# Two source tiles in one VectorE operation: paired maximum and add in a five-layer graph network

### What is the reference?

```python
def _sage_pool_layer(x, src, dst, ...):            # twice
    m = relu(x[src] @ W_pool + b_pool)
    agg = segment_max(m, dst, num_segments=N_NODES)
    return x @ W_self + agg @ W_neigh + bias

for i in range(3):                                  # _L1_gnn_ref
    agg = segment_sum(x[src] * edge_atten, dst, num_segments=n)
    h = (agg + x) @ W1[i] + b1[i]
    ...                                             # batch norm, relu, second matmul, relu
```

### What was edited?

In the maximum layers one operation takes the four banks of two source tiles and a doubled accumulator. It waits for both tiles, and the folds of both follow it. In the sum layers the multiply stays as it was, one for each tile; the add takes two tiles at once, after the multiply of the next even tile. The products and copied weights have six places instead of three, and these lie in the half of the ring buffer that holds the codes in layer 0.

```diff
-        prod = [scr[:, (2 + i) * BLOCK:(3 + i) * BLOCK] for i in range(3)]
+        prod = [ring_f[:, RING * CHUNK // 4 + i * BLOCK:RING * CHUNK // 4 + (i + 1) * BLOCK] for i in range(PRODS)]
+        acc_pair = scr[:, 0:2 * BLOCK]
+        prod_pair = [ring_f[:, RING * CHUNK // 4 + i * BLOCK:RING * CHUNK // 4 + (i + 2) * BLOCK] for i in range(0, PRODS, 2)]
...
-                    if hi >= 5:
-                        sc.wait_ge(tile_added, turn * (NT - 2) + ((k - MAX_PASSES) * BLOCKS * (NT - 2) + hi - 4 + BUMP))
-                    to, at = acc[hi] if hi < 2 else prod[hi % 3], 4 * (hi % 2) + 2
+                    if hi >= PRODS + 2:
+
+                        pair_end = hi - hi % 2 - PRODS + 2
+                        sc.wait_ge(tile_added, turn * (NT - 2) + ((k - MAX_PASSES) * BLOCKS * (NT - 2) + pair_end - 2 + BUMP))
+                    to, at = acc[hi] if hi < 2 else prod[hi % PRODS], 4 * (hi % 2) + 2
...
+                    at = 4 * (c % 2)
+                    v.wait_ge(tile_ps, turn * NT + (k * BLOCKS * NT + 2 * c + 2 + BUMP))
+                    if c:
+                        v.wait_ge(tile_done, turn * NT + (k * BLOCKS * NT + 2 * c + BUMP))
+                    if ahead:
+                        await_codes(*ahead)
+                    to, of = quarters(acc_pair), psum[:, at:at + 4, 0:HALF_BLOCK]
+                    if c == 0:
+                        v.tensor_scalar(to, of, 0.0, None, ALU.max).then_inc(tile_done, 2)
+                    else:
+                        v.tensor_tensor(to, of, to, ALU.max).then_inc(tile_done, 2)
+                    if ahead:
+                        expand_chunk(*ahead)
                     for hi in (2 * c, 2 * c + 1):
-                        at = 2 * (hi % 4)
-                        v.wait_ge(tile_ps, turn * NT + (k * BLOCKS * NT + hi + 1 + BUMP))
-                        if hi >= 2:
-                            v.wait_ge(tile_done, turn * NT + (k * BLOCKS * NT + hi - 1 + BUMP))
...
-                            v.tensor_tensor(to, of, to, ALU.max).then_inc(tile_done, 1)
...
                         fold_steps(k, turn, hi)
...
-                def add_tile(hi):
-                    v.wait_ge(tile_done, turn * NT + (done + hi + 1))
-                    if hi >= 4:
-                        v.wait_ge(tile_added, turn * (NT - 2) + (added + hi - 3))
-                    v.tensor_tensor(acc[hi % 2], acc[hi % 2], prod[hi % 3], ALU.add).then_inc(tile_added, 1)
+
+                def add_pair(c):
+                    v.wait_ge(tile_done, turn * NT + (done + 2 * c + 2))
+                    if c >= 2:
+                        v.wait_ge(tile_added, turn * (NT - 2) + (added + 2 * c - 2))
+                    v.tensor_tensor(acc_pair, acc_pair, prod_pair[c % (PRODS // 2)], ALU.add).then_inc(tile_added, 2)
...
-                        if hi >= 3:
-                            add_tile(hi - 1)
+                        if hi % 2 == 0 and c >= 2:
+                            add_pair(c - 1)
...
-                add_tile(NT - 1)
+                add_pair(CHUNKS - 1)
```

More of the change, by code:

```diff
@@ L56 @@
 W_TILES = 7
+PRODS = 6
 W_CHUNKS = NT // W_TILES
@@ L1286, in halves, with quarters @@
                 return ap.rearrange("p (h n) -> p h n", h=2)
+            def quarters(ap):
+                return ap.rearrange("p (h n) -> p h n", h=4)
             def await_codes(turn, c):
@@ L1317, in max_block @@
                         ahead = (turn + 1, c + AHEAD - CHUNKS)
-                    for hi in (2 * c, 2 * c + 1):
-                        at = 2 * (hi % 4)
-                        v.wait_ge(tile_ps, turn * NT + (k * BLOCKS * NT + hi + 1 + BUMP))
-                        if hi >= 2:
-                            v.wait_ge(tile_done, turn * NT + (k * BLOCKS * NT + hi - 1 + BUMP))
[L1323 to L1328, removed]
-                            v.tensor_tensor(to, of, to, ALU.max).then_inc(tile_done, 1)
-                        if ahead and hi % 2 == 0:
-                            expand_chunk(*ahead)
+                    at = 4 * (c % 2)
[11 more added lines that the diff above has]
+                        expand_chunk(*ahead)
+                    for hi in (2 * c, 2 * c + 1):
                         fold_steps(k, turn, hi)
@@ L1350, in sum_block @@
                         v.wait_ge(tile_ps, turn * NT + (k * BLOCKS * NT + hi + 1 + BUMP))
-                        to = halves(acc[hi] if hi < 2 else prod[hi % 3])
+                        to = halves(acc[hi] if hi < 2 else prod[hi % PRODS])
                         v.wait_ge(w_copied, turn * NT + ((k - MAX_PASSES) * BLOCKS * NT + hi + 1 + BUMP))
                         v.tensor_tensor(to, psum[:, at:at + 2, 0:HALF_BLOCK], to, ALU.mult).then_inc(tile_done, 1)
-                        if hi >= 3:
-                            add_tile(hi - 1)
+                        if hi % 2 == 0 and c >= 2:
+                            add_pair(c - 1)
                         if hi == 0:
```

### Where does the old version spend its time?

One profiled execution on the slowest core, in us unless ns is written; L12 is line 12 of the kernel. 1 busy time (PEld: TensorE's weight loads), 2 busy tenths in 40 slices (PEclk: granted clock), 3 DMA queues, 4 the chain that ended last, 5 costly groups with the idle time before them and its releaser, 6 DMA issues.

```text
span 10042.5 us, 188603 instructions
## 1 busy us (share of the span) xinstructions
PE 5967.4 (59%) x57703; PEld 3583.4 (36%) x57703; DVE 8824.6 (88%) x17837; ACT 3429.9 (34%) x3765; POOL 6551.2 (65%) x5174
## 2 busy tenths in 40 slices
PE   1000222255555658888677777777777777777777
PEld 0000111133333334555444444444444444444444
DVE  7499999977777767878899999989999998999998
ACT  0000222366666640000233333333333334333333
POOL 2731777544444427777488877758888856888884
PEclk8555555588888889889899999999999999999999
DMA  4200111299999978888455555536555544555554
GB/s 137 58 22 14 12 12 12 58 308 309 307 310 311 319 238 182 209 196 192 149 132 134 135 133 133 132 106 135 137 134 134 133 117 120 139 133 135 132 135 116
DMA packets 756528, 1496.17 MB, mean 149 GB/s; under 512 B 305229, under 2 KB 318984, under 8 KB 754588
## 3 DMA queue, kind: packets, MB, share of 16 engines
q1 hardware_dynamic: 492441, 1030.82, 31.0%
q0 software_dynamic: 169648, 174.14, 18.2%
q10 hardware_dynamic: 93268, 277.07, 6.9%
HBM read 1159.71 MB, written 321.78 MB: 148 GB/s over the span
## 4 chain that ended last, share of the span: by engine, by line
DVE 44%; PE 21%; issue 15%; DMA 14%; POOL 2%; ACT 2%; DVEq 1%; SPq 0%; ACTq 0%
PE psum L1705 15%; DVE scr L1353 10%; DVE ring L1221 10%; DMA ring<-codes 10%; DVE scr L1344 9%; DVE state L1272 5%; PE psum L1716 4%; DMA ring<-dense 3%; DVE ring L1297 2%; ACT ring L866 1%; DVE node L1149 1%; POOL rows L651 1%; POOL ring L638 1%; DVE node L1184 1%; DMA ring<-in_dst,agg_t 1%
## 5 line engine op out<-in xcount | busy, mean ns | idle before, releaser
L651 POOL DMA_INDIRECT rows<-table,idx_list x3640 | 4867.8, 1337 | 2149.9 <-issue 1069.6
L1705 PE MATMUL psum<-ring,parts 128*64 128x448 fp8e4 x41160 | 4676.7, 369 | 2289.7 <-DVE scr L1353 1312.4
L1705 PEld LDWEIGHTS psum<-ring,parts 128*64 128x64 bf16 x41160 | 2632.5, 113 | 4321.4 <-issue 3595.6
L881 ACT COPY scr<-psum 128x896 f32<-128x896 f32 x2058 | 1861.3, 905 | 2938.1 <-PE psum L1716 2850.6
L1353 DVE TENSOR_TENSOR scr<-psum,scr 128x896 f32<-128x896 f32 x2058 | 2237.7, 1087 | 162.4 <-ACT scr L881 111.6
L1344 DVE TENSOR_TENSOR scr<-scr 128x896 f32<-128x896 f32 x2016 | 2188.6, 1086 | 0.0
L1329 DVE TENSOR_TENSOR scr<-psum,scr 128x896 f32<-128x896 f32 x1344 | 1457.5, 1084 | 542.0 <-DMA ring<-codes 383.6
L866 ACT CAST ring<-ring 128x1792 fp8e4<-128x1792 bf16 x686 | 1122.1, 1683 | 568.2 <-DVE ring L1297 565.4
L1716 PE MATMUL psum<-w_ring,w_pick 128*64 128x448 bf16 x8232 | 1196.9, 358 | 0.0
L1272 DVE SCALAR_TENSOR_TENSOR state<-state,same_st,rows 128x64 f32<-128x64 f32 x3640 | 1027.8, 282 | 57.0 <-DMA rows<-table,idx_list 35.9
L646 POOL DMA_INDIRECT weight_list<-ell_w_d,scr x728 | 699.3, 961 | 457.8 <-issue 240.4
(11 more groups left out here) (201 smaller groups left out, 2515.9 us busy)
## 6 DMA issues: line engine op xcount, KB each, us to landing
ring<-dense SPq DMA_DIRECT2D x1372, 448.0 KB
ring<-codes SPq DMA_DIRECT2D x686, 448.0 KB
dense<-ring ACTq DMA_DIRECT2D x343, 448.0 KB, 6.8
list_sums<-state ACTq DMA_DIRECT2D x280, 416.0 KB
rows<-table,idx_list POOLq DMA_INDIRECT x3640
w_ring<-codes SPq DMA_DIRECT2D x882, 24.5 KB
table<-node SPq DMA_DIRECT2D x60, 256.0 KB, 3.0
weight_list<-ell_w_d,scr POOLq DMA_INDIRECT x728
```

The lines of the kernel that those rows point to most:

```text
L651: pool.indirect_dma_start(out=rows[:, s, i, :], out_offset=None, in_=table, in_offset=bass.IndirectOffsetOnAxis(ap=at, axis=0)).then_inc(g ...
L881: sc.copy(to.rearrange("p (h n) -> p h n", h=2), psum[:, at:at + 2, 0:HALF_BLOCK]).then_inc(w_copied, 1)
L1705: last = pe.matmul(bank[at + half][h * D:(h + 1) * D, 0:HALF_BLOCK], part[:, tile], of, start=n == 0, stop=n == 2)
```

### How long did it take before?

| what | value |
|---|---|
| median time of the runs | 10022.4 us |
| profiled execution: time / span | 10044.3 us / 10042.5 us |
| VectorE (DVE) busy | 8824.6 us, 88% |
| TensorE (PE) busy | 5967.4 us, 59% |
| GpSimd (POOL) busy | 6551.2 us, 65% |
| ScalarE (ACT) busy | 3429.9 us, 34% |
| L1329, maximum, 896 elements | x1344, mean 1084 ns |
| L1353, multiply, 896 elements | x2058, mean 1087 ns; idle before it 162.4 us in all |
| L1344, add, 896 elements | x2016, mean 1086 ns |
| L1254, weighing of gathered rows, 832 elements | mean 1021 ns |
| DMA share, 3000 to 3300 us (layer 0) | 0.98 |
| VectorE busy, 3000 to 3300 us (layer 0) | 227.91 us |
| L651, a gather on GpSimd at 4103 us (layer 1) | 0.94 us, 0.30 us before the next |
| L1272 beginning to L1329 beginning at 4104 us | 0.19 us |

### Did it help?

About level: a run takes 0.27% more time than it did.

The changed kernel takes 10048.48 us (median of 10 runs, 10041.0 to 10060.0) against 10020.67 us for the kernel before in the same comparison (10 runs, 10016.43 to 10030.8). The ratio is 1.0027, 95% interval 1.0018 to 1.0035: about 28 us slower. The profiled execution has a span of 10058.2 us against 10042.5 us.

The account below looks back on a forecast made before the run. Transfers were taken to bound the first maximum layer, GpSimd's gathers the second, VectorE the sum layers, with the TensorE and ScalarE chain limiting their gain. Nothing in the maximum layers and -30 us in the sum layers gave 9992 us, range 9925 to 10045.

Parts of the forecast that it names:

- Transfers hold the pace of the first maximum layer: First maximum layer: the 16 DMA engines are 98% busy, so VectorE's order was claimed to hardly matter.
- the gathers on GpSimd cover VectorE's loss: Second maximum layer: gathers fill 289 of 300 us, hiding VectorE's 0.05 us loss per pair; nothing, at most +20 us.
- The sum layers gain 30 us: Sum layers: about 0.03 us a pair remains of 0.09; 1029 pairs give -30 us.
- the chain through TensorE and ScalarE: Sum layers: from an odd multiply to the odd one two pairs on, 8.72 us, 4.36 us a pair.
- The way to a slower kernel: Sum layers: TensorE's second tile costs 1.7 us, +51 us; second layer +20 us; 10093 us; chance of slower 0.16.
- The fixed cost of an operation: Sum layers: about 0.09 us of each 1.00 us operation is fixed; one operation fewer gives 4.30 us a pair.

### Why was the prediction wrong?

The forecast was 9992 us, faster, from a gain of 30 us in the sum layers and nothing lost elsewhere. The kernel is 28 us slower. The differences below are taken from the ratios to the kernel before, since the kernels were timed on different occasions. By these ratios the three places measured +50 us (layer 0), +26 us (layer 1) and -49 us (sum layers). The main cause is layer 0: with the paired maximum the expansion of the loaded codes runs later, behind the maximum of two tiles instead of one. Delaying the expansion alone, with no paired maximum and no adjacent folds, cost 58 us (10020.65 us, ratio 1.0009, against 0.9951 with the paired add alone); putting it ahead of the paired maximum made the changed kernel 81 us faster (9952.03 us, ratio 0.9946).

- **"Transfers hold the pace of the first maximum layer, so VectorE's order hardly matters."** This is the step that failed. The 98% share of the DMA engines was read as a fixed limit. But a load starts only when ScalarE has narrowed an earlier chunk, which waits for VectorE's expansion, which waits for a load. A busy share says that some packet was under way, not that the rate could not change: 303 GB/s before, 297 with the pair, 298 with only the expansion delayed, 315 with the expansion first, at shares of 0.96 to 0.99. A block of layer 0 took 244.0 us before and 250.9 after; 250.1 with only the expansion delayed; 235.6 with it first.
- **"In the second maximum layer the gathers on GpSimd cover VectorE's loss: nothing, at most 20 us."** The loss itself was forecast well: 0.05 us a pair, measured 0.06 (2.45 us a pair after, 2.39 before), from two adjacent folds that hold VectorE for 0.51 us (0.56 at times) where apart they take 0.38. It was not covered. A gather waits until a fold has freed the place for its row; these waits grew from 24 to 48 us while the rest of the layer stayed at 1119 to 1120 us. With the pair kept in layer 1 alone the kernel took 9981.09 us, 26 us more than without any pair (ratio 0.9977 against 0.9951, intervals that just touch; the traces give 23 us). When the second fold of each pair did not wait for the first, the middle one of the pairs took 2.38 us instead of 2.46, and the changed kernel got 54 us faster (9982.46 us), about half in each maximum layer by the traces.
- **"The sum layers gain 30 us, since the uneven multiplies bring the chain through TensorE and ScalarE to 4.36 us a pair, where VectorE alone would need 4.30."** The direction was right, the limit only in part. In smooth stretches VectorE itself sets 4.32 us a pair, without a gap between its operations: TensorE does run two tiles without a gap, 1.51 us apart, and the copy is ready 0.06 us before its multiply. From an odd multiply over the chain to the even multiply behind it the forecast had 5.61 us; the trace has 5.52, and 0.06 of these are slack. From 4.39 to 4.32 over 1029 pairs would be 72 us; about 28 us of it went into more idle time in front of the multiply, most of it for ScalarE (176 us from 5300 to 9900 us after, 148 before). The traces give 53 us, and the paired add alone gained 49 us (ratio 0.9951).
- The way to a slower kernel that the forecast named, with a chance of 0.16 for slower, was a gap between TensorE's two tiles in the sum layers. It did not come. The loss came from layer 0, for which the forecast had no term.
- **The fixed cost of an operation**, taken as 0.09 us, is 0.07 by start times (1.93 us for the pair, 2.00 for two). By durations it looks like 0.16 us (2 x 1086 less 2010 ns), because the next operation starts before the last one's duration is over. The Trainium skill, VectorE: DVE Perf Modes, § The TRN2 errata, gives (N+151)/0.96 ns for an fp32 add: 1091 and 2024 ns here, estimates from that page, and the durations of 1086 and 2010 ns agree within 1%. The formula gives the duration, not the pace; taking its difference as the gain would have more than doubled it.

What stays open: with the order of the pair but two short maxima the kernel had a ratio of 1.0009, with the long one 1.0027. The intervals touch (0.9999 to 1.0019 and 1.0018 to 1.0035), and the two were timed on different occasions. That four banks are handed back at once, and so the first two later, would fit, but no run isolates it. In layer 0 the share of the adjacent folds is open as well: with a free second fold its blocks fell from 250.9 to 245.3 us, and the late expansion alone already gives the whole loss, so the two do not add up. That both are stages of one ring would explain it, but this is not shown. Single maxima with folds between them and the expansion in front of both were not tried.

### What carries over to other kernels?

A nearly full DMA share is no licence to reorder the engine that feeds the loads: follow what each load waits for, and if that leads back to the engine you change, treat its order as critical and put the step that frees the next load first. When two operations are merged, look at what stood between them: here each merge of two maxima saved 0.07 us and put two dependent short operations behind each other, which costs 0.13 us (0.51 instead of 0.38). An engine that is not the limit can still hand on its delay, if the limiting engine waits for it to free a place. Judge such a change stage by stage: a gain of 49 us in the sum layers stood against a loss of 76 us in the maximum layers. The paired add alone (ratio 0.9951) keeps the gain without the loss; the pair with the expansion in front (0.9946) is as fast within the intervals.

### What did the runs show of the hardware?

- Two dependent operations of 128x64 elements on VectorE, with a wait between them, hold it for 0.51 us, at times 0.56 (layer 1 of the changed kernel); where the second neither waits nor reads the first one's result, for as little as 0.39 us. The Trainium skill, VectorE: DVE Perf Modes, § The DRAIN you can't avoid, says of a series of copies that a semaphore after each costs nothing extra; for these short folds, where the second needs the first one's result, the traces do not agree, and the measurement decides. The runs do not part the wait from the dependence.
- Behind an fp32 add of 896 elements the next operation on VectorE starts after 1.00 us, behind one of 1792 elements after 1.93 us, though their durations are 1.09 and 2.01 us.
- A gather on GpSimd is 0.94 us long beside a maximum that reads PSUM, 1.89 us beside a single add whose two sources lie in SBUF, and 2.76 us beside the paired add, where it ends 0.8 us after the add. The Trainium skill, GPSIMD Engine Reference, § Key points, names contention with VectorE operations that have two SBUF inputs, and the traces agree.
